# Graph network kernel: the first layer of pairs 1 to 7 aggregates over the adjacency before it applies its weights

## The reference, cut to what the change touches

16 graphs of 512 nodes and 128 features, all in float32. The first layer is a graph convolution with self loops and symmetric degree scaling; a residual and a layer norm follow. The second layer (a convolution of 17 taps, distance-weighted messages and a GRU cell) reads the result and is left out here; its messages are masked by adjT.

## Time and profile before

| quantity | value |
| --- | --- |
| time, median of 3 runs | 444.54 us (444.48 to 447.63) |
| profiled execution | 446.99 us |
| its span | 445.2 us |
| mean granted TensorE clock | 0.974 of full speed |
| TensorE matmul (PE) busy | 422.3 us (95%) |
| TensorE weight load (PEld) busy | 357.3 us (80%) |
| VectorE (DVE) busy | 356.9 us (80%) |
| ScalarE (ACT) busy | 259.0 us (58%) |
| GpSimd (POOL) busy | 110.5 us (25%) |
| chain that ended last | PE 83%, DVE 4%, DMA 4%, ACT 4%, issue 2% |
| DMA | 48.74 MB, mean 109 GB/s |

### The profile page before, as it was taken

How to read it: one execution, slowest core, us unless ns; L and a number is a source line. 1 busy time by engine, 2 the same in 40 slices (tenths; PEclk the granted TensorE clock), 3 DMA queues, 4 the chain that set the end, 5 groups by cost and what they waited for, 6 DMA issues and landing times.

```text
span 445.2 us, 7576 instructions
## 1 busy us (share of the span) xinstructions
PE 422.3 (95%) x2657; PEld 357.3 (80%) x2657; DVE 356.9 (80%) x912; ACT 259.0 (58%) x526; POOL 110.5 (25%) x109
## 2 busy tenths in 40 slices
PE   7785998999999999999999999999999999999992
PEld 6674977889878988789878997789878997789581
DVE  2687758699778998699778998699778988699745
ACT  3346652766737673767737673767737574666533
POOL 1421010322214150321304150322304141321313
PEclk9796899999999999999999999999999999999997
DMA  7950082102921075102922066101922063000101
GB/s 260 369 199 24 2 320 82 55 17 90 301 76 56 1 255 194 49 25 66 314 78 65 1 241 211 48 24 45 308 98 72 1 224 109 1 1 0 49 1 47
DMA packets 37302, 48.74 MB, mean 109 GB/s; under 512 B 1552, under 2 KB 18576, under 8 KB 37136
## 3 DMA queue, kind: packets, MB, share of 16 engines
q1 hardware_dynamic: 37264, 48.25, 31.8%
HBM read 44.05 MB, written 4.19 MB: 108 GB/s over the span
## 4 chain that ended last, share of the span: by engine, by line
PE 83%; DVE 4%; DMA 4%; ACT 4%; issue 2%; POOL 1%; DVEq 0%; POOLq 0%; ACTq 0%; SPq 0%
PE ps L313 16%; PE ps L314 16%; PE ps L315 16%; PE ps L330 12%; PE ps L421 10%; PE ps L362 3%; PE ps L321 3%; DMA adjN<-in_adjN 2%; DMA xT<-in_xT 2%; ACT adjN L574 2%; PE ps L372 2%; PE ps L342 2%; PE ps L484 1%; PE ps L414 1%; POOL rstd L1221 1%
## 5 line engine op out<-in xcount | busy, mean ns | idle before, releaser
L313 PE MATMUL ps<-sig_h,w2h 128*128 128x256 f32 x320 | 93.6, 292 | 1.0 <-issue 1.0
L314 PE MATMUL ps<-sig_l,w2h 128*128 128x256 f32 x320 | 91.4, 286 | 0.0
L315 PE MATMUL ps<-sig_h,w2l 128*128 128x256 f32 x320 | 91.3, 285 | 0.0
L1221 POOL TENSOR_TENSOR rstd<-rstd,neg_half 128x4 f32<-128x4 f32 x32 | 47.1, 1470 | 150.1 <-DVE rstd L808 146.8
L313 PEld LDWEIGHTS ps<-sig_h,w2h 128*128 128x128 f32 x320 | 61.3, 192 | 3.8 <-issue 3.5
L330 PEld LDWEIGHTS ps<-yd,adjT 128*128 128x128 f32 x512 | 58.3, 192 | 6.6 <-issue 5.0
L330 PE MATMUL ps<-yd,adjT 128*128 128x128 f32 x512 | 58.8, 275 | 2.8 <-DMA adjT<-in_adjT 1.5
L314 PEld LDWEIGHTS ps<-sig_l,w2h 128*128 128x128 f32 x320 | 61.1, 191 | 0.3
L315 PEld LDWEIGHTS ps<-sig_h,w2l 128*128 128x128 f32 x320 | 61.2, 191 | 0.0
L561 ACT ACTIVATE xN<-xN,shift,rstd 128x128 f32<-128x128 f32 x64 | 26.4, 483 | 58.4 <-DVE shift L813 58.3
L421 PE MATMUL ps<-em,msg 128*128 128x512 f32 x128 | 57.4, 592 | 0.0
(11 more groups left out here) (147 smaller groups left out, 932.0 us busy)
## 6 DMA issues: line engine op xcount, KB each, us to landing
adjT<-in_adjT SPq DMA_DIRECT2D x16, 1024.0 KB, 7.4
adjN<-in_adjN SPq DMA_DIRECT2D x15, 1024.0 KB, 6.0
xT<-in_xT SPq DMA_DIRECT2D x16, 256.0 KB, 6.1
xN<-in_xN SPq DMA_DIRECT2D x16, 256.0 KB, 2.8
out<-mixed SPq DMA_DIRECT2D x16, 256.0 KB, 2.7
em<-in_w2T SPq DMA_DIRECT2D x1, 1088.0 KB, 10.7
adjN<-in_adjN SPq DMA_DIRECT2D x2, 512.0 KB, 3.7
gate_tiles<-in_staged SPq DMA_DIRECT2D x1, 576.0 KB, 12.3
```

Of the source, the lines that this page charges most:

```text
L313: nc.tensor.matmul(o, wh, parts[0], start=start, stop=False)
L314: nc.tensor.matmul(o, wh, parts[1], start=False, stop=False)
L315: return nc.tensor.matmul(o, wl, parts[0], start=False, stop=stop)
L1221: nc.gpsimd.tensor_tensor(out_, src, neg_half[:, 0:out_.shape[1]], ALU.pow).then_inc(done, 1)
```

```diff
@@ -107,7 +107,7 @@
         adjN = sb("adjN", [P, NB, N + 1])
-        xT = two("xT", [P, N])
+        xT = aggT = two("xT", [P, N])
         deg = two("deg", [P, NB])
@@ -165,6 +165,7 @@
+        self_loops = [bass.AP(tensor=v[:].tensor, offset=v[:].offset, ap=[list(v[:].ap[0]), [N + P, NB], [1, P]]) for v in adjT]
         X1_BANK, MSG_BANK, Y1_BANK, ADJ_BANK, Y_BANK = (4, 5), (4, 5), (0, 2), (4, 5), (4, 5)
@@ -187,6 +188,8 @@
         xN_in = [sem(f"xN_in{s}") for s in range(2)]
+        restored = [sem(f"restored{s}") for s in range(2)]
+        loops_ok, agg_ok = sem("loops_ok"), sem("agg_ok")
         out_stored = [sem(f"out_stored{s}") for s in range(2)]
@@ -240,11 +243,8 @@
-            def load_features(pair, s, reuse):
-                g = bass.ds(pair * 2 + s, 1)
-                if reuse:
-                    sync.wait_ge(y_mm, after(pair - 1, s))
-                sync.dma_start(xT[s][:], t["xT"][g].rearrange("a p n -> p (a n)")).then_inc(xT_in[s], 16)
+            def load_first_features(s):
+                sync.dma_start(xT[s][:], t["xT"][s:s + 1].rearrange("a p n -> p (a n)")).then_inc(xT_in[s], 16)
@@ -262,6 +262,12 @@
+            def restore_edges(pair, s):
+
+                sync.wait_ge(l0_mm, after(pair, s))
+                edges = t["adjT"][bass.ds(pair * 2 + s, 1)]
+                sync.dma_start(self_loops[s], bass.AP(tensor=edges.tensor, offset=edges.offset, ap=[[N, P], [P * N + P, NB], [1, P]])).then_inc(restored[s], 16)
+
             def store(pair, s):
@@ -269,14 +275,17 @@
                     load_degrees(pair + 1, 0, True)
-                    for s in range(2):
-                        load_features(pair + 1, s, True)
-                        load_nodes(pair + 1, s, True)
+                    load_nodes(pair + 1, 0, True)
+                    load_nodes(pair + 1, 1, True)
                     load_degrees(pair + 1, 1, True)
                     load_edges(pair + 1, 1, True)
+                    restore_edges(pair + 1, 0)
                 if not first:
                     store(pair - 1, 0)
+                if not last:
+                    restore_edges(pair + 1, 1)
+                if not first:
                     store(pair - 1, 1)
@@ -284,13 +293,13 @@
             sync.dma_start(first_weights[:], t["first_weights"]).then_inc(first_in, 16)
-            load_features(0, 0, False)
+            load_first_features(0)
             load_edges(0, 0, False)
             load_degrees(0, 1, True)
-            load_features(0, 1, False)
+            load_first_features(1)
             sync.dma_start(w2, t["w2T"]).then_inc(taps_in, 16)
@@ -314,22 +323,36 @@
-            def first_layer_in(pair, s):
-
-                pe.wait_ge(xT_in[s], loaded(pair))
+            def first_layer_in(s):
+
+                pe.wait_ge(xT_in[s], 16)
                 for b in range(NB):
-            def first_layer_adj(pair, s):
-                pe.wait_ge(adjT_in[s], loaded(pair))
-                pe.wait_ge(yd_ok, after(pair, s))
+            def first_layer_adj(s):
+                pe.wait_ge(adjT_in[s], 16)
+                pe.wait_ge(yd_ok, s + 1)
                 for nb in range(NB):
                 mm.then_inc(l0_mm, 1)
+
+            def aggregate(pair, s):
+
+                pe.wait_ge(loops_ok, after(pair - 1, s))
+                pe.wait_ge(yd_ok, after(pair, s))
+                for mb in range(NB):
+                    mm = nc.tensor.matmul(bank(ADJ_BANK[s]), yd[s][:, mb, :], adjT[s][:, mb, :], start=mb == 0, stop=mb == NB - 1)
+                mm.then_inc(l0_mm, 1)
+
+            def aggregate_through(pair, s):
+                pe.wait_ge(agg_ok, after(pair - 1, s))
+                for b in range(NB):
+                    mm = nc.tensor.matmul(bank(Y_BANK[s])[:, b * D:(b + 1) * D], aggT[s][:, b * P:(b + 1) * P], w0T, start=True, stop=True)
+                mm.then_inc(y_mm, 1)
@@ -439,12 +462,14 @@
-            def gates_n(pair, par, s, first):
+            def gate_n_hidden(pair, par, s, first):
                 if s == 1:
                 split3(bank(GATE_HN), whhh[:, cols(2)], whhl[:, cols(2)], (x1h[par][s], x1l[par][s]), True, True).then_inc(hn_mm, 1)
+
+            def gate_n_input(pair, s):
                 if s == 1:
@@ -498,22 +523,23 @@
                 pe.wait_ge(exp_ok, after(pair, 1))
-                if not last:
-                    for s in range(2):
-                        first_layer_in(pair + 1, s)
                 gather(pair, 0)
                 if not last:
-                    first_layer_adj(pair + 1, 0)
-                    first_layer_adj(pair + 1, 1)
+                    aggregate(pair + 1, 0)
+                    aggregate(pair + 1, 1)
+                    aggregate_through(pair + 1, 0)
                 gather(pair, 1)
+                if not last:
+                    aggregate_through(pair + 1, 1)
                 if first:
                 gate(pair, par, 0, GATE_R, first)
+                gate_n_hidden(pair, par, 0, first)
                 if not last:
                 gate(pair, par, 0, GATE_Z, first)
-                gates_n(pair, par, 0, first)
+                gate_n_input(pair, 0)
                 if not last:
@@ -528,17 +554,18 @@
                 else:
-                    gates_n(pair, par, 1, first)
+                    gate_n_hidden(pair, par, 1, first)
+                    gate_n_input(pair, 1)
             pe.wait_ge(first_in, 16)
-            first_layer_in(0, 0)
-            first_layer_adj(0, 0)
-            first_layer_in(0, 1)
+            first_layer_in(0)
+            first_layer_adj(0)
+            first_layer_in(1)
             spare_products(6)
             transpose_x1(0, 0)
-            first_layer_adj(0, 1)
+            first_layer_adj(1)
             pe.wait_ge(w_hi, X1_WEIGHTS)
@@ -578,6 +605,10 @@
+            def aggregate_out(pair, s):
+                act.wait_ge(l0_mm, after(pair, s))
+                nc.scalar.activation(aggT[s][:], bank(ADJ_BANK[s]), ACT.Copy).then_inc(agg_ok, 1)
+
             def x1_norm(pair, s):
@@ -706,17 +737,14 @@
                     new_state(pair - 1, 1)
+                if not last:
+                    degree(pair + 1, 0)
                 exps(pair, 0, first)
-                if not last:
-                    degree(pair + 1, 0)
                 exps(pair, 1, first)
                     degree(pair + 1, 1)
-                if not first:
-                    out_norm(pair - 1, 0)
-                    out_norm(pair - 1, 1)
                 if first:
@@ -724,8 +752,16 @@
                 if not last:
+                    aggregate_out(pair + 1, 0)
+                if not first:
+                    out_norm(pair - 1, 0)
+                if not last:
+                    aggregate_out(pair + 1, 1)
+                if not first:
+                    out_norm(pair - 1, 1)
+                gather_out(pair, 1)
+                if not last:
                     x1_norm(pair + 1, 0)
-                gather_out(pair, 1)
                 gate_r_out(pair, 0, first)
@@ -814,16 +850,26 @@
                 dve.wait_ge(dinv_ok, after(pair, s))
-                dve.wait_ge(y_mm, after(pair, s))
-                nc.vector.tensor_tensor(yd[s][:], blocks(bank(Y_BANK[s])), dinv[s][:].unsqueeze(2).to_broadcast([P, NB, D]),
+                if pair == 0:
+                    dve.wait_ge(y_mm, after(pair, s))
+                    source = blocks(bank(Y_BANK[s]))
+                else:
+                    dve.wait_ge(xN_in[s], loaded(pair))
+                    source = xN[s][:]
+                nc.vector.tensor_tensor(yd[s][:], source, dinv[s][:].unsqueeze(2).to_broadcast([P, NB, D]),
                                         ALU.mult).then_inc(yd_ok, 1)
                 dve.wait_ge(l0_mm, after(pair, s))
-                nc.vector.tensor_tensor(z[s][:], blocks(bank(ADJ_BANK[s])), yd[s][:], ALU.add).then_inc(sum_ok, 1)
-                dve.wait_ge(sum_ok, after(pair, s))
-                for b in range(NB):
-                    nc.vector.scalar_tensor_tensor(z[s][:, b, :], z[s][:, b, :], dinv[s][:, b:b + 1],
+                if pair > 0:
+                    dve.wait_ge(y_mm, after(pair, s))
+                total = blocks(bank(Y_BANK[s]))
+                if pair == 0:
+                    nc.vector.tensor_tensor(z[s][:], total, yd[s][:], ALU.add).then_inc(sum_ok, 1)
+                    dve.wait_ge(sum_ok, s + 1)
+                    total = z[s]
+                for b in range(NB):
+                    nc.vector.scalar_tensor_tensor(z[s][:, b, :], total[:, b, :], dinv[s][:, b:b + 1],
                                                    b0_rep[:], ALU.mult, ALU.add).then_inc(z_ok, 1)
@@ -924,6 +970,8 @@
                 dve.wait_ge(exp_ok, after(pair, s))
+                if pair > 0:
+                    dve.wait_ge(restored[s], loaded(pair - 1))
                 nc.vector.tensor_tensor(em[s], em[s], adjT[s][:], ALU.mult).then_inc(em_ok, 1)
@@ -1060,17 +1108,19 @@
                     second_norm(pair - 1, 0)
```

(32 more changed lines are left out.)

## The result

| | before | after |
| --- | --- | --- |
| median of 20 runs, us | 445.72 (444.16 to 449.3) | 443.33 (441.08 to 446.79) |
| ratio to the kernel before | 1 | 0.9948 (95% interval 0.9927 to 0.997) |
| span of the profiled execution, us | 445.2 | 442.6 |
| mean granted TensorE clock | 0.974 | 0.981 |

A forecast was written before the change was run, and what follows sets the result against it. The prediction took TensorE, busy 95% of the span, to bound the kernel. It took 444.5 us less 1.8 for the wider aggregation, rounded to 443.0 us, between 440.5 and 447.0, with chance 0.76 of landing within 1%.

The forecast's parts named there:

- the middle bodies are bound by TensorE's own products: Seven middle bodies: TensorE, busy 95% of the span, hardly waits, so only shortening its own work wins time.
- the wide ones save almost nothing: First-layer aggregation: 512-wide products take 3.44 us a graph against 3.57, about 1.8 us over 14 graphs.
- GpSimd's addition, ScalarE's copy and the restore: Work added in the first layer, claimed to lie beside TensorE's path; no time was added for it.
- 0.4 us of slack for the norm: Return from the norm on ScalarE to TensorE's transpose: slack estimated to shrink from 1.2 to 0.4 us, no lasting wait.
- the two waits in the first layer: TensorE's listed first-layer waits: claimed to happen once each, so the seven middle bodies hardly wait.
- the way to end slower: Seven bodies: later adjacency or the norm's chain makes TensorE wait some 0.8 us each; 5.6 less 1.8, about 448 us.
- The lighter VectorE: VectorE loses an addition of 0.69 us a graph, claimed not to be what TensorE waits for.
- The dropped loads of features: The feature loads go, claimed not to be what TensorE waits for; no gain was counted.

## Why the prediction was right, and what it left out

The kernel went from 445.72 to 443.33 us, a ratio of 0.9948 (0.9927 to 0.997); the prediction had said 443.0 us, from 440.5 to 447.0, and most likely within 1%. Two things make the gain: TensorE's aggregation with 512 columns moving is 0.28 us shorter for each of seven pairs, and a wait of 1.29 us in the first body is gone, because ScalarE sums the degrees of the next pair's slot 0 earlier. The prediction had the first and not the second. Below, a period is the time from a mark that each body has once to the same mark in the next body.

1. **Right: the middle bodies are bound by TensorE's own products, and the wide ones save almost nothing.** The prediction took 3.44 us a graph in place of 3.57, some 1.8 us in all. Measured, two graphs take 6.86 in place of 7.14 us, 0.28 us a pair and 2.0 us over seven pairs. With the wide products cut to 128 columns again, and all else of the change kept, the middle period went from 50.05 back to 50.34 us, that of the kernel before. Both forms move the same columns; 48 weight loads fewer for each pair save 0.28 us, 6 ns each, though one load takes 190 ns by the trace. Nearly all of their time was hidden.

2. **Right: GpSimd's addition, ScalarE's copy and the restore lie beside the path.** With addition and restore left out the first periods were 49.60 and 50.06 us, against 49.65 and 50.05 with them. ScalarE's copy was not left out in any run; TensorE waits for it nowhere in the trace of the change. The prediction estimated 0.4 us of slack for the norm on its way back to TensorE, and so much it is: in the middle pair the norm ends at 229.58 and the transpose starts at 229.98. As the prediction gave no working for that figure, its exactness is partly luck.

3. **Left out: a wait that could go.** The prediction said that time could be won only by shortening TensorE's own work, since the two waits in the first layer happen once each. Its rows were 3.8 and 1.5 us, both in the start-up; the same view of the kernel before has a third, `PE ps L330 <- DVE yd L818: 1.3, 1, 1.3`, which is 1.29 us in the first body, and this one was in the change's reach. There ScalarE summed the degrees of slot 0 late, so the adjacency of slot 1 came late (ScalarE waited 2.63 us for it), the gate weights were split late (VectorE waited 3.28 us for them), and the scaling behind them was late. The change moves the degree sums ahead of the first exponential. That move alone, made in the kernel before, took its first period from 51.42 to 49.93 us and gave a ratio of 0.996 (0.9933 to 0.9987). So 1.49 us of the gain has nothing to do with the order of the products. In the new order the scaling has to come early as well: with the scaling of slot 0 put back in the first body alone, TensorE waited 2.04 us there.

4. **Right in kind, and averted: the way to end slower.** The prediction named a later adjacency (load, then addition) that makes TensorE wait in each of seven bodies, 5.6 us in all, about 448 us. With the degree sums put back behind the exponential and all else of the change kept, TensorE waited 5.1 us for the addition in seven bodies, and the kernel took 450.17 us against 446.12 for the kernel before beside it, ratio 1.0076 (1.0051 to 1.0102). What decides the sign of this change is thus not the width but that one move on ScalarE.

5. **Given back at the end.** From the last pair's mark to the end takes 37.81 us where it took 37.18. In the last body the gate waits 0.72 us for the second layer's norm of the pair before, which ScalarE now does behind its copy of the first gathered messages; before, it waited 0.37 us there, for VectorE. That is 0.35 us. Another 0.24 us lies in the last two transposes, 0.68 in place of 0.44 us, at a granted clock of 0.79 in place of 1.00; with the aggregation cut to 128 columns and the last body as in the change they took 0.44 us, so this part changes from one execution to the next.

The sum by the two traces: 2.0 us from the width and 1.5 us from the degree sums, less 0.63 at the end and 0.22 in the start-up, makes 2.6 us; the medians say 2.4. The lighter VectorE has no part in it, and VectorE did not even become lighter: it is busy 359.3 us where it was 356.9. The dropped loads of features have none either, since the width alone accounts for the middle periods. The nearness of 443.0 to 443.33 is in part luck: the kernel before measured 445.72 where the prediction started from 444.5, and the total holds a gain of 1.5 us and a loss of 0.63 us that the prediction did not have.

## What to carry to other kernels

Read every wait on the bound engine's list and ask of each whether the change moves what released it, even one that happens once: here a single wait of 1.3 us was worth nearly as much as six bodies of better products (1.49 against 1.68 us). Where a new step is put between a load and its use, trace back what frees the buffer and what stands ahead of it in the queue; the order of two lines on an engine with time to spare decided between half a per cent faster and three quarters of a per cent slower. Here 48 fewer weight loads of 190 ns saved 6 ns each, so look at the distance between products and not at the duration of a load.

## What the runs showed of the hardware

An idle TensorE can cost more than its idle time. With the scaling late in the first body TensorE stood still for 2.04 us; the granted clock was 1.00 before, 0.81 in the stretch with the wait and 0.68 in the next, a mix of the two levels 1.2 and 2.4 GHz, and the products behind it took 1.77 us longer. That is one execution, the longest of the twelve of that kernel. In the kernel before, a wait of 1.29 us at the same place left the clock at 1.00, and so did one of 1.71 us in a middle body with the degree sums late. The length of the wait does not decide it alone: ahead of the last four transposes the kernel before waited 2.05 us and the clock behind it was 1.00, after the change it waited 2.04 us and the clock was 0.79.

At a granted clock of 1.00 too, a short wait cost more than the trace lists as idle. With the degree sums late, bodies in which TensorE waited 0.31 to 0.33 us had periods 0.56 to 0.60 us longer than in the change. What makes the difference stays open.

VectorE's instructions were longer while GpSimd worked on the adjacency. VectorE scales the features in 0.68 us, and took up to 1.76 us where GpSimd's addition ran beside it; without the additions the longest was 0.69. Over the whole execution VectorE was busy 359.3 us with the additions and 348.6 us without them. So the work that the change took off VectorE (14 additions of 0.69 us) came back as longer instructions; 6.4 us of it are in the shift of the norm, 32 instructions on four columns (11.7 us in all with the additions, 5.3 without). Minimum, median and maximum in ns, of the change and then of the kernel without self loops:

```profile
L859 DVE TENSOR_TENSOR yd<-xN,dinv x14: 677/684/1764, 59.6 to 367.5; 128x512 f32<-128x512 f32 x14
```

```profile
L856 DVE TENSOR_TENSOR yd<-xN,dinv x14: 680/682/686, 57.5 to 363.8; 128x512 f32<-128x512 f32 x14
```

The Trainium skill's page "SBUF — State Buffer", section "SBUF: two separate sides", says that VectorE and GpSimd share a pair of ports as an exclusive lock, which an instruction of VectorE with two SBUF inputs needs against an operation of GpSimd that reads SBUF: the first holds it to its end and the other is blocked. The trace agrees within what it can show. In the first body of the change the addition ran from 64.86 to 66.56, and the scaling, which reads two SBUF tiles, was issued at 65.34 and ended at 67.10, 0.54 us behind the addition. A scaling that began only there would have ended 0.14 us later; times on GpSimd are rough. The timelines of GpSimd and of VectorE in the change:

```profile
64.86 1.70 POOL L1279 TENSOR_TENSOR adjT<-adjT,first_weights 128x512 f32<-128x512 f32 x1 [1.28 <-DMA adjT<-in_adjT]
```

```profile
65.34 1.76 DVE L859 TENSOR_TENSOR yd<-xN,dinv 128x512 f32<-128x512 f32 x1
```

It cost the change nothing: the first period is 49.65 us with the additions and 49.60 without. With the scaling put late in the first body it did cost, for there TensorE waited for a scaling that took 1.76 us.
